# Two graph-attention layers on one core: first block reordered, ring shared by both layers and filled ahead of them

## The chip, the cores and the metric

The kernel runs on one core of one Trainium2 chip. The metric is the time of one execution on the device in microseconds; of the kernel before there are three runs.

## What is computed

A graph of 6250 nodes with 128 features and 206250 directed edges, sorted by destination; every edge has 64 attributes. `segment` stands for a sum or maximum over the edges of a destination node.

```python
h = maximum(layernorm(x), 0)
# layer 0: GATv2, 4 heads of 32, loops with the mean attribute added
xl, xr, ee = h @ Wl + bl, h @ Wr + br, attr @ We
score = sum_c(leaky_relu(xl[src] + xr[dst] + ee, 0.2) * att)
alpha = segment_softmax(score, dst)
out = segment_sum(alpha * xl[src], dst) + bias_out
x = x + relu(graph_norm(out))          # mean and variance over all nodes
h = maximum(layernorm(x), 0)
# layer 1: GAT, 8 heads of 16, loops added
xw = h @ W
e = leaky_relu((xw * att_src)[src] + (xw * att_dst)[dst], 0.2)
out = segment_sum(xw[src] * segment_softmax(e, dst), dst) + bias
x = x + relu(out)
```

## The kernel before

The program is a row of blocks with a barrier of all engines between two of them: `constants`, `prepare`, `edges` for layer 0, `middle`, `edges` for layer 1, `finish`.

**prepare** (L147 to L510) does two things. It makes the table of source rows (128 features and 4 partial scores, 132 floats a node) and stores it in HBM; the rows of the destinations (`xr`, L430) stay in SBUF. Nodes stand in 49 windows of 128. x comes in transposed (`xT`, L440), PE centres four windows at a time by one matmul (L464), ScalarE makes the relu and the square (L417, L420), PE the variance of each node (L472), then a window is projected on both weights at once (L479), and VectorE and ScalarE take the two halves out, scaled by one over the deviation (L362, L430). POOL stores the table in four parts (L239). The other thing are the tables of steps: VectorE counts, for each of 5 x 128 steps, which group of edges and which window it joins (L318), POOL fetches the destinations of those groups (L235), VectorE turns them into keys and compares neighbours (L368 to L389). Keys at the ends of rows go through HBM (L272 to L276), and so do the reset flags (L281) and their sums (L284, L287). PE and ScalarE turn keys and flags (L488, L437).

**edges** (L566 to L1174) goes through the 206250 edges in 538 groups of 3 tiles of 128. A step is a group together with a window (of 128 destinations) that it touches: 586 steps, in batches of 5, 118 of them. POOL (L679 to L702) issues for each tile one indirect DMA, a gather of the 128 source rows of its edges (L684), into a ring of 16 groups (`SLOTS`). Before it refills a slot it waits until VectorE has weighed the last step of the group that was there (`val_made`). After group g is issued, `land` waits for group g - 1 and announces it (L690). In layer 0 VectorE adds the gathered rows to the messages that PE has made (L975), weighs by the attention vector (L984), reduces to scores (L990); a maximum by destination is scanned (L1018 to L1073), ScalarE takes exponentials (L782, L784), VectorE weighs the rows (L1104), PE sums them by a one-hot matrix (L891), and VectorE adds that to the accumulator of the window (L1116). In layer 1 VectorE adds only scores (L1006). SP loads the reset flags, and in layer 0 the attributes. At its beginning VectorE clears the whole accumulator (L928), and ScalarE and PE wait for that (`prepared`). A batch's weighing lies one batch behind its scores, and its sums two.

**middle** (L1175 to L1630) adds the loops to layer 0, normalises over the graph, adds x, projects for layer 1 and stores the second table in four parts (L1285); POOL has added a bias to its rows (L1316). **finish** adds the loops to layer 1 and writes the output.

The order of work in each block is written out by hand, engine by engine. The diff touches `prepare`, `edges`, `middle`, `program` and `kernel`.

## Time and profile before

| what | us |
|---|---|
| median of 3 runs (lowest, highest) | 4383.13 (4381.75, 4385.6) |
| the profiled execution, its own time | 4375.91 |
| its span, from first to last instruction | 4374.1 |
| PE busy | 3331.4 (76%) |
| DVE (VectorE) busy | 3161.1 (72%) |
| POOL (GpSimd) busy | 3126.6 (71%) |
| ACT (ScalarE) busy | 2618.0 (60%) |

Busy shares are means over stages of different kinds. A row of a timeline reads: start in us, length in us, engine, line, operation, what it writes and reads, how many are merged; in brackets how long the engine stood idle before it and what ended that. A row of windows reads: stretch and its length, then for PE, PEld, DVE, ACT and POOL the busy time and the number of instructions, then the granted clock of TensorE as a share, the DMA engines' share and GB/s.

### The profile page before, as it was taken

How to read it: one execution, taken by the hardware profiler on the slowest of the kernel's cores; microseconds unless marked ns; L12 is line 12 of the kernel's file. 1: busy time of each engine (PE TensorE's matmuls, PEld its weight loads, DVE VectorE, ACT ScalarE, POOL GpSimd, SP SyncE). 2: the span in 40 equal slices, each digit the busy share in tenths (PEclk: the TensorE clock that was granted, in tenths of full speed). 3: DMA queues.
4: the chain of work that ended last, by engine and by line, in shares of the span. 5: the costliest groups of instructions: out<-in, count | busy, mean ns of one | idle time of the engine just before them, and what ended most of it. 6: DMA issues, size and time to landing. Idle time of an engine off the chain costs nothing. (4 is left out here: it accounts for less than half of the span.)

```text
span 4374.1 us, 102732 instructions
## 1 busy us (share of the span) xinstructions
PE 3331.4 (76%) x22344; PEld 2892.6 (66%) x22345; DVE 3161.1 (72%) x9790; ACT 2618.0 (60%) x7733; POOL 3126.6 (71%) x3299
## 2 busy tenths in 40 slices
PE   6899999999999999999746656666666666766664
PEld 4788888888888888888634555555555555555553
DVE  4888888888888888888865656556556556556556
ACT  3666666666666666666347666666666666666662
POOL 1777777777777777777517777777777777777774
PEclk8999999999999999999866777777777777677776
DMA  3544444444444444444333222222222222222223
GB/s 92 121 114 113 114 114 113 113 115 113 114 112 114 113 115 113 113 114 113 82 103 78 60 59 59 61 59 59 60 60 59 60 60 59 60 59 59 60 59 87
DMA packets 460838, 383.35 MB, mean 88 GB/s; under 512 B 306531, under 2 KB 405446, under 8 KB 460586
## 3 DMA queue, kind: packets, MB, share of 16 engines
q0 software_dynamic: 104464, 225.97, 23.3%
q1 hardware_dynamic: 349098, 148.72, 13.7%
q10 hardware_dynamic: 7024, 6.42, 0.5%
q14 instruction: 231, 1.89, 0.1%
q8 instruction: 21, 0.34, 0.0%
HBM read 366.67 MB, written 14.15 MB: 87 GB/s over the span
## 5 line engine op out<-in xcount | busy, mean ns | idle before, releaser
L684 POOL DMA_INDIRECT gat_rows<-table,src_k x1614 | 1531.7, 949 | 496.9 <-issue 467.4
L684 POOL DMA_INDIRECT gatv_rows<-table,src_k x1614 | 1526.6, 946 | 492.8 <-issue 467.2
L849 PE MATMUL gatv_msg<-we,gatv_attrT 128*128 128x132 f32 x3516 | 715.9, 286 | 19.2 <-issue 5.6
L891 PE MATMUL gatv_agg<-gatv_val,gatv_hot 128*128 128x201 f32 x3516 | 709.5, 338 | 24.1 <-DVE acc L1116 21.0
L891 PE MATMUL gat_agg<-gat_val,gat_hot 128*128 128x144 f32 x3516 | 692.5, 347 | 2.2 <-DVE acc L1116 2.2
L851 PE MATMUL gatv_msg<-xr,gatv_hotT 128*128 x3516 | 690.9, 279 | 0.0
L891 PEld LDWEIGHTS gat_agg<-gat_val,gat_hot 128*128 128x128 f32 x3516 | 625.1, 246 | 6.3 <-issue 3.1
L776 ACT ACTIVATE gat_hotT<-gat_hotT_ps 128x384 bf16<-128x384 f32 x586 | 281.2, 480 | 560.0 <-PE gat_hotT_ps L826 559.5
L758 ACT ACTIVATE gat_hot<-iota,gat_place 128x128 f32<-128x128 f32 x1758 | 573.5, 390 | 70.5 <-PE gat_agg L891 59.0
L891 PEld LDWEIGHTS gatv_agg<-gatv_val,gatv_hot 128*128 128x128 f32 x3516 | 586.3, 193 | 34.3 <-issue 32.8
L849 PEld LDWEIGHTS gatv_msg<-we,gatv_attrT 128*128 128x128 f32 x3516 | 536.0, 192 | 78.0 <-issue 74.0
L758 ACT ACTIVATE gatv_hot<-iota,gatv_place 128x128 f32<-128x128 f32 x1758 | 572.0, 390 | 17.3 <-DVE gatv_attrT L934 14.4
L776 ACT ACTIVATE gatv_hotT<-gatv_hotT_ps 128x384 f32<-128x384 f32 x586 | 286.5, 489 | 425.7 <-PE gatv_hotT_ps L826 412.3
L851 PEld LDWEIGHTS gatv_msg<-xr,gatv_hotT 128*128 128x128 f32 x3516 | 539.0, 192 | 0.0
L975 DVE TENSOR_TENSOR gatv_msg<-gatv_msg,gatv_rows 128x396 f32<-128x396 f32 x586 | 335.6, 573 | 203.4 <-POOLq L690 157.3
L826 PE MATMUL gat_hotT_ps<-ident,gat_hot 128*128 128x128 f32 x1758 | 403.0, 351 | 45.6 <-ACT gat_hot L765 23.4
L1006 DVE TENSOR_TENSOR gat_raw<-gat_raw,gat_rows 128x24 f32<-128x24 f32 x586 | 117.3, 200 | 436.8 <-POOLq L690 257.4
L861 PE MATMUL gat_mx<-ident,gat_score 128*120 128x128 f32 x118 | 49.5, 419 | 496.9 <-DVE gat_score L1011 496.9
L1116 DVE TENSOR_TENSOR acc<-gat_agg,acc 128x144 f32 x586 | 180.1, 307 | 287.1 <-PE gat_agg L891 273.2
L861 PEld LDWEIGHTS gat_mx<-ident,gat_score 128*120 128x120 f32 x118 | 20.1, 170 | 520.9 <-issue 520.9
L765 ACT ACTIVATE gatv_hot<-gatv_hot,ones 128x384 f32<-128x384 f32 x586 | 356.2, 608 | 0.1
L765 ACT ACTIVATE gat_hot<-gat_hot,ones 128x384 f32<-128x384 f32 x586 | 355.3, 606 | 0.1
(272 smaller groups left out, 5695.6 us busy)
## 6 DMA issues: line engine op xcount, KB each, us to landing
gatv_attrT<-in_attrT SPq DMA_DIRECT2D x586, 96.0 KB
gatv_val<-in_attr SPq DMA_DIRECT2D x586, 96.0 KB
gatv_rows<-table,src_k POOLq DMA_INDIRECT x1614
gat_rows<-table,src_k POOLq DMA_INDIRECT x1614
gat_res<-resets_r SPq DMA_DIRECT2D x118, 60.5 KB
gatv_res<-resets_r SPq DMA_DIRECT2D x118, 30.2 KB
own<-table SPq DMA_DIRECT2D x1, 3332.0 KB, 14.9
m_own<-table SPq DMA_DIRECT2D x7, 462.0 KB, 7.3
```

The source lines that it names most:

```text
L684: pool.indirect_dma_start(rows[:, at:at + RW], None, lay.table, bass.IndirectOffsetOnAxis(t.src_k[:, group * GS + j:group * GS + j + 1], 0 ...
L758: ins = act.activation(hot[b.slot][:, s, :], t.iota[:, :], ACT.Abs, bias=place[b.slot][:, s:s + 1])
L765: act.activation(part, part, ACT.Relu, scale=-1.0, bias=t.ones[:, 0:1]).then_inc(hot_made, 1)
L776: act.activation(hotT[step_slot(b, q)][:, :], hotT_ps[:, 0:GS * P], ACT.Copy).then_inc(hotT_made, 1)
L826: ins = pe.transpose(hotT_ps[:, j * P:(j + 1) * P], hot[b.slot][:, q * GS + j, :], t.ident[:, :])
L849: pe.matmul(out, attrT[q][:, j * P:(j + 1) * P], t.we[:, :, :].rearrange("k h r -> k (h r)"), start=True, stop=False)
L851: ins = pe.matmul(out, turned_hot[:, j * P:(j + 1) * P], dst, start=False, stop=True)
L861: pe.transpose(mx[0:HG, 0:P], score[c.slot][:, :, :].rearrange("p h g -> p (h g)"), t.ident[:, :]).then_inc(turned, 1)
L891: ins = pe.matmul(agg[q % 2][:, 0:VW], hot[c.slot][:, s, :], val[c.slot][:, s, :], start=j == 0, stop=j == GS - 1)
L975: dve.tensor_tensor(part, part, rows_of(need), ALU.add).then_inc(msg_added, 1)
L1006: dve.tensor_tensor(part, part, rows_of(need).rearrange("p (g h r) -> p g h r", h=H, r=R)[:, :, :, C], ALU.add).then_inc(joined, 1)
L1116: dve.tensor_tensor(a, agg[q % 2][:, 0:VW], a, ALU.add).then_inc(added, 1)
```

## The change

- **prepare** takes x by rows: partition p holds nodes 49p to 49p + 48. VectorE makes mean and variance with `bn_stats`, ScalarE normalises each window (scale and bias by partition), PE turns four windows, ScalarE puts them back into `hT` in the order of nodes, so that a window's columns there are 49 apart (`by_tile`). PE first projects all table rows, three windows to a bank (`rows`), then the rows of the destinations (`dst_rows`); both are taken out without a scale. Statistics, weights, counting and keys are interleaved with that in a new order.
- The keys at the ends of rows are shifted by PE with a matrix instead of going through HBM. The sums of resets are loaded back in the next block, behind its first loads.
- POOL issues the gathers of the first 6 groups (18) at the end of prepare, after the table is stored, and those of layer 1's first group (3) at the end of middle, after its table is stored. The ring is one tile for both layers; in prepare its free slots hold small tiles.
- The two tiles behind the last edge (of 1614) are not gathered.
- The accumulator is cleared in nine pieces, one in each of the first nine steps, and only the first rescaling waits for them.

```diff
-AHEAD = 5
+EARLY = 6
+FIRST_ROWS = 9
+CLEARS = 9
+PARTED = [(0, 2), (2, 5), (5, 8), (8, 13)]
+KEPT_TRIOS = [6, 11, 15, 17]
+NEXT = 1
+FULL = -(-EDGES // P)
...
+        spare = t.ring[:, EARLY * GS * RW:SLOTS * GS * RW]
+        by_tile = hT[:, :].rearrange("d (p w) -> d w p", w=WINDOWS)
...
         @block.gpsimd   # prepare
...
-            for a, b in STORES:
-                pool.wait_ge(staged, b)
-                pool.dma_start(lay.table[a * P:b * P, :].rearrange("(w p) d -> p w d", p=P), stage[:, a:b, :]).then_inc(stored, 16)
-            pool.wait_ge(stored, 16 * len(STORES))
+            at = 0
+            for i in KEPT_TRIOS:
+                to = trio(i - 1).stop
+                pool.wait_ge(staged, i)
+                pool.dma_start(lay.table.rearrange("(p w) d -> p w d", w=WINDOWS)[:, at:to, :], stage[:, at:to, :]).then_inc(stored, 16)
+                at = to
+            pool.wait_ge(src_in, 16)
+            pool.wait_ge(stored, 16 * len(KEPT_TRIOS))
+            for group in range(EARLY):
+                for j in range(GS):
+                    at = (group * GS + j) * RW
+                    pool.indirect_dma_start(t.ring[:, at:at + RW], None, lay.table,
+                                            bass.IndirectOffsetOnAxis(t.src_k[:, group * GS + j:group * GS + j + 1], 0)).then_inc(t.gathered0[group % 4], 16)
...
+            def statistics(g):
+                w = windows_of(g)
+                dve.wait_ge(x_in[g], 16)
+                for i in range(w.start, w.stop):
+                    dve.bn_stats(stats[:, i, :], x[:, i, :]).then_inc(counted_nodes, 1)
...
+            def gains(g):
+                w = windows_of(g)
+                dve.wait_ge(rooted, g + 1)
+                dve.reciprocal(std[:, w], std[:, w]).then_inc(inverted, 1)
...
+            def stage_rows(i):
+                w = trio(i)
+                k = len(w)
+                dve.wait_ge(made, i + 1)
+                dve.tensor_tensor(stage[:, w.start:w.stop, :], out[i % 3][:, 0:k * RW].rearrange("p (w r) -> p w r", r=RW),
+                                  bc(bias[:, :].unsqueeze(1), P, k, RW), ALU.add).then_inc(staged, 1)
...
-            count_steps()
+            count_ends()
+            statistics(0)
+            gains(0)
+            statistics(1)
             make_weights()
             keep_bias()
-            spreads(0)
+            gains(1)
+            statistics(2)
             stage_rows(0)
+            gains(2)
             stage_rows(1)
-            for c in range(KC):
-                make_keys(c)
+            count_step(0)
+            stage_rows(2)
+            count_step(1)
+            statistics(3)
+            stage_rows(3)
+            gains(3)
+            for c in range(2, KC):
+                count_step(c)
+                stage_rows(c + 2)
+            place_steps()
+            for i in range(KC + 2, 9):
+                stage_rows(i)
+            make_edge_weights()
+            for i in range(9, TRIOS):
+                stage_rows(i)
+                if i >= 12:
+                    make_keys(i - 12)
             compare()
-            stage_rows(2)
-            stage_rows(3)
-            spreads(1)
             compare_ends()
+            flag_lasts()
             sum_resets()
...
+            def keep_h(q):   # ScalarE
+                act.wait_ge(h_turned, q + 1)
+                k = len(quad(q))
+                act.activation(by_tile[:, quad(q).start:quad(q).stop, :], hT_ps[q % 2][:, 0:k * P].rearrange("d (w p) -> d w p", p=P),
+                               ACT.Copy).then_inc(hT_kept, 1)
...
+            for i in range(FIRST_ROWS):   # TensorE, after the last rows(i)
+                dst_rows(i)
+            pe.wait_ge(spread, 2)
             for i in range(KC):
                 turn(i)
-            for q in range(QUADS - AHEAD, QUADS):
-                rows(q)
+            shift_keys()
+            for i in range(FIRST_ROWS, TRIOS):
+                dst_rows(i)
             for i in range(KC, 2 * KC):
                 turn(i)
...
+            def tiles(group):   # edges, POOL
+
+                return min(GS, FULL - group * GS)
...
-                gather(group, slot, free)
+                if group >= early:
+                    gather(group, slot, free)
                 if group:
-                    land((group - 1) % SLOTS, (group - 1) // SLOTS)
+                    land(group - 1)
...
                 kit.retire(sp, t.over)
+                load(FIRST)
+                sp.wait_ge(t.sums_out, 32)
+                sp.dma_start(t.rsum_f, io.tab_f[0:1, :]).then_inc(t.rsums_in, 16)
+                sp.dma_start(t.rsum_b, io.tab_f[1:2, :]).then_inc(t.rsums_in, 16)
...
-            dve.memset(t.acc[:, :], 0.0).then_inc(prepared, 1)
...
+                    if b.no * NG + q < CLEARS:
+                        clear(b.no * NG + q)
...
+            pool.wait_ge(stored, 16 * len(STORES))   # middle, POOL
+            for j in range(NEXT * GS):
+                pool.indirect_dma_start(t.ring[:, j * RW1:(j + 1) * RW1], None, lay.table,
+                                        bass.IndirectOffsetOnAxis(t.src_k[:, j:j + 1], 0)).then_inc(t.gathered1[j // GS], 16)
```

## Rows read from the trace of the kernel before

**Rows 1.** The page, costliest groups: the gathers of layer 0 (busy, mean ns, idle before).

```profile
L684 POOL DMA_INDIRECT gatv_rows<-table,src_k x1614 | 1526.6, 946 | 492.8 <-issue 467.2
```

**Rows 2.** Busy time by stage: prepare, gathers, tail and middle, gathers.

```profile
0.00:104.39 104.39, 71.56 (x254) 49.31 (x255) 47.29 (x122) 40.98 (x90) 11.81 (x23) 0.87 0.39 95
104.39:2124.42 2020.03, 1866.99 (x13400) 1673.16 (x13400) 1762.13 (x5116) 1243.55 (x3747) 1527.19 (x1620) 0.98 0.48 113
2124.42:2290.32 165.90, 90.72 (x480) 78.02 (x478) 117.01 (x280) 57.20 (x140) 39.74 (x36) 0.69 0.33 83
2290.32:4318.82 2028.50, 1286.21 (x8137) 1078.49 (x8138) 1190.73 (x4187) 1271.58 (x3747) 1531.74 (x1614) 0.77 0.28 63
```

**Rows 3.** Timeline of POOL: edges of the two series of gathers.

```profile
104.37 0.19 POOL L670 MEMSET gatv_chain_r<- 1x128 f32 x1 [4.66 <-POOLq L151]
...
105.22 1.03 POOL L684 DMA_INDIRECT gatv_rows<-table,src_k  x1 [0.20 <-issue]
...
2123.48 0.94 POOL L684 DMA_INDIRECT gatv_rows<-table,src_k  x1 [0.30 <-issue]
...
2290.32 0.99 POOL L684 DMA_INDIRECT gat_rows<-table,src_k  x1 [0.16 <-issue]
```

**Rows 4.** Waits of POOL in layer 0: total, times, longest.

```profile
POOL gatv_rows L684 <- DVE gatv_val L1104: 20.1, 66, 0.3
```

**Rows 5.** Timeline: barrier, clearing, first weighings of layer 0; first of layer 1.

```profile
104.39 0.32 ACT L740 ACTIVATE gatv_place<-rel_k 128x15 f32<-128x15 bf16 x2 [1.65 <-PEq L151]
...
106.49 8.27 DVE L928 MEMSET acc<- 128x9849 f32 x1 [7.94 <-issue]
...
151.59 0.56 DVE L1104 TENSOR_TENSOR gatv_val<-gatv_rows,gatv_prob 128x384 f32<-128x384 f32 x1 [1.01 <-issue]
...
166.94 0.54 DVE L1104 TENSOR_TENSOR gatv_val<-gatv_rows,gatv_prob 128x384 f32<-128x384 f32 x1
...
2329.94 1.02 DVE L1104 TENSOR_TENSOR gat_val<-gat_rows,gat_prob 128x384 f32<-128x384 f32 x2 [1.08 <-ACT gat_prob L782]
```

**Rows 6.** Busy time: counting, weights, five keys; small operations of one spread in middle.

```profile
9.60:15.25 5.65, 4.04 (x12) 2.45 (x11) 5.35 (x22) 2.17 (x4) 3.46 (x4) 1.00 1.02 405
19.55:22.70 3.15, 3.15 (x11) 2.38 (x10) 2.76 (x11) 1.08 (x2) 0.00 (x0) 1.00 1.53 199
38.05:47.08 9.03, 2.77 (x16) 1.99 (x14) 8.65 (x21) 1.46 (x3) 0.00 (x0) 0.82 0.01 1
2246.23:2247.70 1.47, 0.00 (x0) 0.00 (x0) 1.05 (x7) 0.53 (x2) 0.00 (x0) 0.50 0.00 0
```

**Rows 7.** Timeline of VectorE in middle: statistics, eviction of three windows.

```profile
2232.36 0.88 DVE L1576 BATCH_NORM_STATS2 m_stats<-xr 128x6 f32<-128x128 f32 x4
...
2251.69 0.57 DVE L1602 TENSOR_TENSOR acc<-m_bank,m_std 128x408 f32<-128x408 f32 x1
```

**Rows 8.** Timeline of ScalarE in middle: normalising four windows, copying four turned ones.

```profile
2238.49 1.28 ACT L1423 ACTIVATE m_hn<-xr,m_nm 128x128 f32<-128x128 f32 x4 [1.16 <-DVE m_nm L1578]
2239.68 0.57 ACT L1429 ACTIVATE m_gT<-m_bank 128x512 f32<-128x512 f32 x1
```

**Rows 9.** DMA issues of prepare: times, KB each, median us to landing.

```profile
resets_r<-rx SPq DMA_DIRECT2D x3, 322.5 KB, 10.1
...
table<-stage POOLq DMA_DIRECT2D x1, 330.0 KB, 4.3
```

**Rows 10.** Timeline of VectorE: last gathered rows used in layer 0; in layer 1.

```profile
2128.00 0.58 DVE L975 TENSOR_TENSOR gatv_msg<-gatv_msg,gatv_rows 128x396 f32<-128x396 f32 x1 [2.39 <-POOLq L690]
...
4316.99 0.20 DVE L1006 TENSOR_TENSOR gat_raw<-gat_raw,gat_rows 128x24 f32<-128x24 f32 x1 [3.25 <-POOLq L690]
...
4328.37 0.20 DVE L1006 TENSOR_TENSOR gat_raw<-gat_raw,gat_rows 128x24 f32<-128x24 f32 x1 [0.38 <-DVE gat_raw L998]
```

**Rows 11.** Timeline of ScalarE in layer 1: exponentials, packed and strided.

```profile
4308.89 0.27 ACT L782 ACTIVATE gat_prob<-gat_dif 128x120 f32<-128x120 f32 x1 [4.12 <-DVE gat_dif L1080]
4309.10 0.39 ACT L784 ACTIVATE gat_val<-gat_dif 128x120 f32<-128x120 f32 x1
```

More of the change, by code:

```diff
@@ L173, in prepare @@
         rx = sb("rx", [P, KC, GE + 1])
-        last = sb("last", [P, KC, GE])
-        tail = sb("tail", [1, 2])
+        node, last = rx[:, :, 0:GE], inside
         sums = sb("sums", [P, 2, KC, GS])
-        xT = sb("xT", [P, NP])
+        x = sb("x_rows", [P, WINDOWS, D])
+        hn = [sb(f"hn{i}", [P, QUAD, D]) for i in range(2)]
         hT = sb("hT", [P, NP])
-        sq = [sb(f"sq{i}", [P, QUAD * P]) for i in range(2)]
-        cent = sb("cent", [P, P])
+        by_tile = hT[:, :].rearrange("d (p w) -> d w p", w=WINDOWS)
         both = sb("w0", [P, 2 * H, R])
@@ L326, in count_steps @@
                 step(dve.tensor_scalar(need[:, :], group_f[:, :], float(GROUPS - 1), 1.0, ALU.min, ALU.add), False)
[L327 to L328 removed]
+                step(dve.tensor_scalar(t.ends, ends_at[0:1, :], 1.0, None, ALU.add))
                 assert n[0] == FOUND
[L331 to L341 removed]
+            att_h = att[:, :].rearrange("p (h c) -> p h c", h=H)
@@ L383, in compare_ends, with flag_lasts @@
                 assert n[0] == RESET
+            def flag_lasts():
+                step(dve.tensor_scalar(last[:, :, :], rx[:, :, 1:GE + 1], 0.0, None, ALU.is_lt), False)
+                assert n[0] == FLAGGED
             def sum_resets():
@@ L466, in variance @@
-            def variance(q):
-                pe.wait_ge(squared, q + 1)
-                if q and q == TRIO[group_of(q)][0]:
-                    pe.wait_ge(var_kept, group_of(q))
-                for w in quad(q):
-                    at = (w - quad(q).start) * P
-                    pe.matmul(var_ps[:, w:w + 1], sq[q % 2][:, at:at + P], t.ones[:, 0:1], start=True, stop=True).then_inc(var_made, 1)
-            def rows(q):
-                for w in quad(q):
-                    if w >= 3:
-                        pe.wait_ge(staged, w - 2)
-                        pe.wait_ge(kept, w - 2)
-                    pe.matmul(out[w % 3][:, 0:2 * RW], hT[:, w * P:(w + 1) * P], both[:, :, :].rearrange("p h r -> p (h r)"),
-                              start=True, stop=True).then_inc(made, 1)
+                    pe.wait_ge(hT_kept, q - 1)
@@ new lines, in turn_h, with free, rows @@
+                for i, w in enumerate(quad(q)):
+                    ins = pe.transpose(hT_ps[q % 2][:, i * P:(i + 1) * P], hn[q % 2][:, i, :], t.ident[:, :])
+                ins.then_inc(h_turned, 1)
+            def free(n):
+                if n >= 3:
+                    if n - 3 < TRIOS:
+                        pe.wait_ge(staged, n - 2)
+                    else:
+                        pe.wait_ge(kept, n - 2 - TRIOS)
+            def rows(i):
+                pe.wait_ge(hT_kept, trio(i)[-1] // QUAD + 1)
+                free(i)
+                for k, w in enumerate(trio(i)):
+                    ins = pe.matmul(out[i % 3][:, k * RW:(k + 1) * RW], by_tile[:, w, :], both[:, 0:H, :].rearrange("p h r -> p (h r)"),
+                                    start=True, stop=True)
+                ins.then_inc(made, 1)
@@ L482, in turn, with dst_rows @@
+            def dst_rows(i):
+                n = TRIOS + i
+                free(n)
+                for k, w in enumerate(trio(i)):
+                    ins = pe.matmul(out[n % 3][:, k * RW:(k + 1) * RW], hT[:, w * P:(w + 1) * P], both[:, H:2 * H, :].rearrange("p h r -> p (h r)"),
+                                    start=True, stop=True)
+                ins.then_inc(made, 1)
             def turn(i):
@@ L489, in turn @@
                 ins.then_inc(turned_ready, 1)
-            pe.wait_ge(spread, 1)
-            for q in range(QUADS):
-                centre(q)
-                if q:
-                    variance(q - 1)
-                if q == AHEAD - 1:
-                    pe.wait_ge(weighed, WEIGHED)
-                    pe.matmul(out[2][:, 0:RW], t.ones[0:1, :], bl[0:1, :, :].rearrange("p h r -> p (h r)"),
-                              start=True, stop=True).then_inc(spread, 1)
-                    pe.wait_ge(spread, 3)
-                if q >= AHEAD:
-                    rows(q - AHEAD)
@@ new lines, in _ @@
+            turn_h(0)
+            turn_h(1)
+            pe.wait_ge(weighed, WEIGHED)
+            pe.matmul(turned[0][:, 0:RW], t.ones[0:1, :], bl[0:1, :, :].rearrange("p h r -> p (h r)"), start=True, stop=True).then_inc(spread, 1)
+            ready = 0
+            for q in range(1, QUADS):
+                if q > 1:
+                    turn_h(q)
+                while ready < TRIOS and trio(ready)[-1] < quad(q - 1).stop:
+                    rows(ready)
+                    ready += 1
+            for i in range(ready, TRIOS):
+                rows(i)
@@ L589, in edges @@
         place = [sb(f"place{i}", [P, G]) for i in range(RING)]
-        rows = sb("rows", [P, SLOTS * GS * RW])
+        rows = t.ring[:, 0:SLOTS * GS * RW]
         hot = [sb(f"hot{i}", [P, G, P]) for i in range(RING)]
@@ L624, in edges @@
         ENDS, INITS, GAPS = P, 3 * P, 3 * P + 8
-        gathered = [kit.sem(f"{lay.n}_gathered{i}", lasting=True) for i in range(4)]
+        gathered = t.gathered0 if edge else t.gathered1
+        early = EARLY if edge else NEXT
         landed = sem("landed")
@@ L681, in gather @@
                 settle(pool)
-                for j in range(GS):
+                for j in range(tiles(group)):
                     at = (slot * GS + j) * RW
@@ L1852 @@
     io.x = given("x")
-    io.xT = given("xT")
     io.src_cols = given("src_cols")
```

249 lines of the change are left out of this document (129 added, 120 removed).

## The prediction

> **What bounds the kernel now.** I read the costliest groups of the page first, then the busy time by stage, then the timeline of POOL at the edges of the stages, then who waits for whom. Each layer is fed by 1614 gathers of 128 rows that POOL issues. One takes 946 ns and 0.3 us pass before the next [rows 1], so the pitch is (1526.6 + 492.8) / 1614 = 1.251 us. The stages then add up to the whole span [rows 2]: 105 us until the first gather, 2019 us of gathers [rows 3], 166 us of tail and middle block, 2028 us of gathers, 55 us of end. POOL is hardly ever held inside a layer: its waits for the rows buffer are 66 of 0.3 us, no longer than its usual gap [rows 4]. So POOL's issue rate is the bound of both layers, and only what comes before its first gather, between its two series, or after the last one can be saved.
>
> VectorE, however, can become the bound for a moment. The ring holds 16 groups, and gather 49 (group 16) must wait until the first group has been weighed into gatv_val. Before, this gather was due at 105.22 + 48 x 1.249 = 165.2, and the first weighing ended at 152.15 [rows 3, 5]: 13 us of slack. The next batch of five steps followed after 15.35 us [rows 5], while its gathers take 2020 / 586 x 5 = 17.2 us, so compute that starts late catches up 1.9 us a batch.
>
> **The change part by part.** *First block, until the table is stored.* The centring matmuls, the variance matmuls and the per-window evictions go. x comes in by rows and VectorE makes the statistics; the key work and the second projection move behind the table rows. VectorE then has, up to the last staged rows: start at 9.6, where the counting begins [rows 6]; 49 bn_stats at 0.22 = 10.7 us; 17 evictions of three windows at 0.5 (the row has 0.57 for 408 elements; here they are 396, and successive ones overlap a little) = 8.5 [rows 7]; counting and placing of steps 5.65; weights 3.15; four of the five key groups at 9.03 / 5 = 7.2; four sets of small operations at 1.5 plus three more each, some 1.9, = 7.6 [rows 6]. That is 52.4. ScalarE normalises four windows in 1.28 us and copies the transposed four in 0.57 [rows 8], so 13 quads are 24 us; it starts at about 13.6 and is held twice while VectorE has weights or statistics to do (until about 21 and 36.5 by the same durations), which costs VectorE some 3.5 us of waits for the square roots. So rows are staged at about 56; before, POOL was done issuing its last store at 104.37 - 4.66 = 99.7 [rows 3]. The last store (four windows, 264 KB) lands as the 330 KB one did, in about 4 us [rows 9]: table ready at 60 instead of 102 to 103.
>
> *Until the block ends.* POOL issues 18 gathers: 60 + 18 x 1.25 = 82.5. Beside them VectorE finishes keys and comparison (1.8 + 3.5), and then waits for PE, which has nine groups of the second projection, five turns and the shift matmuls in its queue (about 1 us each while ScalarE empties them): the reset flags come at about 69. From there the resets' store needs two more issues and the 10.1 us of before [rows 9], and ScalarE ends at about 80. All of these come close to POOL's 82.5; none is far behind it. The barrier costs 1.65 us [rows 5]: block starts at **B = 84**, where it was 104.39. The sums come back in the next block, behind the first loads on SP's queue; ScalarE wants them only with the second batch, some 27 us later: nothing.
>
> *Start of the layer.* The 8.27 us memset stood ahead of everything on VectorE [rows 5]; now it is nine pieces of 0.92 us between the first nine steps. Eight of them come before the first weighing. The last three of these lie in the second batch, in which VectorE has everything to do (2.8 us); the five before them lie where it waits for messages and may be hidden in part, so between 2.8 and 7.4 us come back. I take 5.4, in the middle. The first weighing ended at 152.15 = block start + 47.8, so now at B + 44.9 = 128.9. POOL, six groups ahead, would want gather 49 at B + 0.85 + 30 x 1.249 = 122.3. So it now **stalls once, for 6.6 us**, and the gather that was issued at 165.2 is issued at 128.9: 36.3 us earlier. From there compute outruns the gathers, and no further stall is due.
>
> *Two tiles less.* They are the last two of a series. In the first layer the last step waits for exactly them: 2.39 us [rows 10]; that is saved, 2.4. In the second layer the last long wait (4316.99) is for the group before, and the last step's rows (4328.37) have no wait ahead of them [rows 10]: saves nothing.
>
> *Second layer's first group.* Its 3.75 us of gathers move ahead of the barrier, but POOL is the one that waits for the stores and then arrives last. The barrier moves back by what the layer saves: zero. Compute starts 3.75 us later and has 5.9 us less memset ahead of it; POOL's slack there is 20 us (gather 49 due at 2350.3 or later, the first weighing at 2329.94 [rows 5]): zero. Between -2 and +2.
>
> **Sum**: 36.3 + 2.4 + 0 = 38.7 us. The profiled execution took 4375.91 us (span 4374.10), and the median of the runs is 4383.13, 7.2 above it. Against its own time the sum gives 4337, against the median 4344.4; I say **4345**.
>
> **A rule that speaks against it.** Transposed rows are now written, and read as weights, with a stride of 49 floats. The nearest row: ScalarE's exponential of 120 elements takes 0.27 us packed and 0.39 with a stride of 17 floats [rows 11], 1 ns an element (another output memory is in that too, so it is an upper bound). For 13 copies of 512 that is up to 6.7 us on ScalarE, and, if the weight loads pay the same, 98 x 128 ns = 12.5 us on PE; the lower bound is nothing. The sum above takes nothing, since VectorE is the longest by some 10 us. The Trainium skill (SBUF — State Buffer, Door 1: The DMA port swizzle) says SBUF is read in lines of 16 bytes and each access that crosses to a new line pays: by that rule every one of these elements pays. The trace agrees for the strided exponential, and no row shows a strided weight load.
>
> A second one is smaller. The store of 330 KB took 4.3 us to land [rows 9], and I take 4 for 264 KB. The Trainium skill (DMA: Bandwidth & Descriptors, Anatomy of one DMA) gives 2.0 us plus bytes over 436 GB/s: 2.6 us for it, an estimate from that page, and a total 1.4 us lower.
>
> **Rivals.** (1) *The first block is longer*, by strided operands or because PE, whose matmuls start at its lower clock, or the second projection holds the flags. With the ring's stall the time moves one to one with B: B = 94 gives 4383.1 - (165.2 - 94 - 44.9) - 2.4 = 4354.4. For: four chains end within 3 us of each other by my sum, and any of them sets B. Chance 0.22. (2) *The lead is kept whole*: the memset pieces hide, weights land early, no stall: 165.2 - 122.3 + 2.4 = 45.3, so 4338. For: PE sets the pace of the first steps, VectorE has gaps there. Chance 0.15. (3) *Slower*: the pitch of the gathers rises, because their descriptors and rows now go to another place, and run beside the block's stores. The place is rows 1, the price 3206 gathers, the deciding point 38.7 / 3206 = 0.012 us a gather; at 0.02 more the time is 4345 + 64 = 4409. For: the second layer's pitch is already 1.257 against 1.251 [rows 2]. Against: it is the same instruction in both layers (946 ns) and kept its pitch beside the 8.27 us memset. Chance 0.03. (4) *The lead is lost*: another wait holds the block until about 120 or compute never catches up: 4375 to 4383. Against: the 15.35 us batch. Chance 0.04.
>
> **How the numbers follow.** The forecast has the remaining 0.56. Faster than 4374.3 (0.2%, 8.8 us, about what a measurement of this kernel can tell from no change) are the forecast and rivals 1 and 2: 0.93. Within 0.2% is rival 4: 0.04. Slower is rival 3: 0.03. Low end: B = 79 and the best case of the memset give 4337, less 3 for the spread of medians: 4334. High end: rival 1 with B at 100, some 4361 to 4362. The forecast's own range is 4339 to 4351.
>
> **What would show it.** Right: the last store of the table issued at 55 to 58; 18 gathers behind it; next block at 82 to 87; one gap of 5 to 8 us before gather 49; the wait of 2.39 us in the first layer's tail gone; the same 165 us between the two series, now with three gathers in it. Wrong: a block start later than 90 with ScalarE or PE as the last to arrive; several long waits of gatv_rows for gatv_val; a pitch other than 1.25; VectorE's waits for rows appearing only hundreds of us into the layer.

## The result, and the profile after

| | before | after |
|---|---|---|
| median of the runs, us | 4382.44 (4 runs, 4380.9 to 4385.6) | 4357.76 (4 runs, 4353.13 to 4360.57) |
| profiled execution, us (its span) | 4375.91 (4374.10) | 4358.33 (4356.5) |
| ratio of after to before | | 0.994, 95% interval 0.9925 to 0.9956 |

The change is worth 24.7 us between these medians, and 27.3 where the experiments ran (4374.9 to 4347.65). The forecast was 38.7. The two profiled executions differ by only 17.6, because that of before was 6.5 under its median and that of after at its own. So stage by stage the profiles are read against each other, and their sum against the medians.

The timeline of POOL in the kernel after, first block, start of the first layer and its end (start us, us, engine, line, operation, what it writes and reads, idle time before it and what ended that):

```profile
41.43 0.60 POOL L249 DMA_DIRECT2D table<-stage  x1
46.67 0.55 POOL L249 DMA_DIRECT2D table<-stage  x1 [4.64 <-DVE stage L391]
54.27 0.53 POOL L249 DMA_DIRECT2D table<-stage  x1 [7.04 <-DVE stage L391]
58.52 0.55 POOL L249 DMA_DIRECT2D table<-stage  x1 [3.72 <-DVE stage L391]
69.81 1.01 POOL L256 DMA_INDIRECT ring<-table,src_k  x1 [10.74 <-DMA table<-stage]
...
91.16 0.94 POOL L256 DMA_INDIRECT ring<-table,src_k  x1 [0.30 <-issue]
95.14 0.20 POOL L748 MEMSET gatv_chain_r<- 1x128 f32 x1 [3.04 <-POOLq L156]
...
96.84 0.95 POOL L766 DMA_INDIRECT ring<-table,src_k  x1 [1.06 <-issue]
...
138.12 0.95 POOL L766 DMA_INDIRECT ring<-table,src_k  x1 [3.96 <-DVE gatv_val L1204]
...
2099.02 0.94 POOL L766 DMA_INDIRECT ring<-table,src_k  x1 [0.31 <-issue]
2132.05 1.84 POOL L1396 TENSOR_TENSOR m_mean<-acc,m_rc 128x448 f32<-128x448 f32 x2 [32.08 <-issue]
```

Read it against [rows 3]. The last store is issued at 58.5, where the forecast had 55 to 58, but the first gather waits 10.7 us for it to land. 18 gathers, a barrier of 5.7 us from the last to the next, 30 more, and then one stall of 3.96 us ahead of gather 49: 138.12, where it was 165.29. That is 27.2 us of lead, about what the medians gain. At gather 1612 (2099.02) it is 22.0 in this pair of profiles.

The DMA issues of the same kernel from 40 to 62 us (KB each, us from issue to landing), which answer to [rows 9]:

```profile
table<-stage POOLq DMA_DIRECT2D x1, 1188.0 KB, 11.6
table<-stage POOLq DMA_DIRECT2D x1, 990.0 KB, 19.0
table<-stage POOLq DMA_DIRECT2D x1, 792.0 KB, 12.8
table<-stage POOLq DMA_DIRECT2D x1, 264.0 KB, 10.5
...
tab_i<-group_i SPq DMA_DIRECT2D x1, 2.5 KB, 11.7
tab_i<-win_i SPq DMA_DIRECT2D x1, 2.5 KB, 16.6
tab_n<-need SPq DMA_DIRECT2D x1, 1.2 KB, 22.0
```

264 KB take 10.5 us where 330 KB took 4.3 before. At the same time SyncE's three stores of the step tables are under way: 640 elements each, every one a descriptor of its own. How the page splits the time of the DMA engines between the two queues from 46 to 64 us (packets, MB, share of 16 engines; q0 carries POOL's stores, q1 SyncE's):

```profile
q0 software_dynamic: 174, 1.18, 94.8%
q1 hardware_dynamic: 1778, 0.01, 8.7%
```

The small packets take little time by themselves. It is the rows' own packets that last longer beside them.

VectorE at the start of the first layer, answering to [rows 5]:

```profile
108.24 0.58 DVE L1068 TENSOR_TENSOR gatv_msg<-gatv_msg,ring 128x396 f32<-128x396 f32 x1 [8.22 <-PE gatv_msg L945]
...
112.53 0.97 DVE L1182 MEMSET acc<- 128x1095 f32 x1 [0.18 <-issue]
...
136.80 0.56 DVE L1204 TENSOR_TENSOR gatv_val<-ring,gatv_prob 128x384 f32<-128x384 f32 x1
```

It waits 8.2 us for the first message (as it did before), 1.9 for the second, and has hardly a gap after that: each of the eight pieces of the clear before the first weighing stands in its path with 0.97 us and 0.18 ahead of it.

### The profile page after: what moved, and what is told of

It reads as the page before. It is cut to its first block and busy times, and to the rows that moved or that the text cites. A ratio compares the mean times of both kernels' runs of the same rounds, so it can differ in the third digit from the quotient of the medians.

```text
span 4356.5 us, 102831 instructions
## 1 busy us (share of the span) xinstructions
PE 3300.3 (76%) x22379; PEld 2877.7 (66%) x22380; DVE 3164.6 (73%) x9853; ACT 2624.8 (60%) x7737; POOL 3128.3 (72%) x3298
## 5 line engine op out<-in xcount | busy, mean ns | idle before, releaser
L766 POOL DMA_INDIRECT ring<-table,src_k x3203 | 3041.4, 950 | 987.8 <-issue 931.6
L985 PE MATMUL gatv_agg<-gatv_val,gatv_hot 128*128 128x201 f32 x3516 | 707.6, 337 | 24.7 <-DVE acc L1216 22.4
L1068 DVE TENSOR_TENSOR gatv_msg<-gatv_msg,ring 128x396 f32<-128x396 f32 x586 | 335.5, 572 | 192.4 <-POOLq L773 143.9
L1099 DVE TENSOR_TENSOR gat_raw<-gat_raw,ring 128x24 f32<-128x24 f32 x586 | 117.5, 201 | 443.3 <-POOLq L773 265.1
L920 PE MATMUL gat_hotT_ps<-ident,gat_hot 128*128 128x128 f32 x1758 | 398.4, 348 | 42.2 <-ACT gat_hot L859 23.7
L1204 DVE TENSOR_TENSOR gat_val<-ring,gat_prob 128x384 f32<-128x384 f32 x586 | 316.6, 540 | 35.8 <-ACT gat_prob L876 31.9
## 6 DMA issues: line engine op xcount, KB each, us to landing
gatv_res<-resets_r SPq DMA_DIRECT2D x118, 30.2 KB
```

What stands on the lines that cost most here:

```text
L766: pool.indirect_dma_start(rows[:, at:at + RW], None, lay.table, bass.IndirectOffsetOnAxis(t.src_k[:, group * GS + j:group * GS + j + 1], 0 ...
L920: ins = pe.transpose(hotT_ps[:, j * P:(j + 1) * P], hot[b.slot][:, q * GS + j, :], t.ident[:, :])
L985: ins = pe.matmul(agg[q % 2][:, 0:VW], hot[c.slot][:, s, :], val[c.slot][:, s, :], start=j == 0, stop=j == GS - 1)
L1068: dve.tensor_tensor(part, part, rows_of(need), ALU.add).then_inc(msg_added, 1)
L1099: dve.tensor_tensor(part, part, rows_of(need).rearrange("p (g h r) -> p g h r", h=H, r=R)[:, :, :, C], ALU.add).then_inc(joined, 1)
L1204: dve.tensor_tensor(val[c.slot][:, part, 0:RW].rearrange("p g (h r) -> p g h r", r=R)[:, :, :, 0:C], rows_of(need).rearrange("p (g h r) -> ...
```

## Experiments

Each kernel was run five times, in three groups, each group beside the kernel before, whose medians there were 4374.4, 4374.9 and 4374.8. Of the results, gather 49 (the time of its issue) tells more than the median, whose runs spread over 3 to 10 us. Four profiles of kernels that are the same up to gather 49 have it at 136.85 to 138.12, so a difference of less than 1.4 us there tells nothing. Gather numbers count from 1 in each layer.

| kernel | gather 1 | gather 49 | median | ratio to before (95%) |
|---|---|---|---|---|
| changed kernel again | 69.52 | 136.85 | 4347.65 | 0.9939 (0.9926 to 0.9953) |
| small tables stored last | 61.45 | 138.37 | 4347.2 | 0.9935 (0.9921 to 0.9948) |
| 4 groups early | 69.65 | 133.24 | 4341.34 | 0.9924 (0.991 to 0.9937) |
| two tiles fetched | 70.04 | 137.94 | 4348.07 | 0.9938 (0.9924 to 0.9951) |
| no group in the middle block | 69.97 | 137.82 | 4344.69 | 0.9932 (0.9918 to 0.9945) |
| tables turned | 61.73 | 129.79 | 4341.62 | 0.9924 (0.991 to 0.9937) |
| tables turned, 4 early | 61.88 | 127.71 | 4335.7 | 0.9914 (0.99 to 0.9927) |
| the same, none in the middle | 61.45 | 129.15 | 4335.62 | 0.9912 (0.9898 to 0.9926) |
| clear in the pause | 69.81 | 134.56 | 4347.0 | 0.9937 (0.9923 to 0.9951) |
| packed transposed rows | 69.33 | 137.19 | 4345.86 | 0.9935 (0.9921 to 0.9948) |
| none early | 82.33 | 142.43 | 4350.56 | 0.9943 (0.9929 to 0.9957) |
| tables turned, clear in the pause | 61.77 | 127.51 | 4339.18 | 0.9918 (0.9904 to 0.9931) |

**The base again.**

> The changed kernel as it is, as the base of this group on the same chip. Every theory expects 0.9944 of the kernel before, within 0.0015; its profile shows how far the pitch of the gathers and the two tails vary with nothing changed: first gather at 69.8, gather 49 at 138.1, from gather 1612 to the middle block's first work 30 to 35 us by the clock granted there.

Measured: 0.9939; gather 49 at 136.85, 1.3 earlier than in the first profile. From gather 49 to gather 1612 it took 2091.60 - 136.85 = 1954.8 us here, 1960.9 in the first profile of the same kernel, and 1955.7 in that of before. So the pitch of the gathers varies by 4 ns (6 us a layer) between executions of one kernel. That is the whole of the lead that seemed to melt from 27.2 to 22.0 within the first layer, and no part of the change. Over all fourteen profiles this stretch takes 1954.7 to 1956.9 us in ten and 1958.8 to 1960.9 in four (the first of the changed kernel, small tables last, two tiles fetched, clear in the pause), and these four are also the longest in the second layer. In this pair of profiles gather 49 holds 28.4 of the 32.8 us between the two spans; 3.0 more arise between the layers.

**Small tables stored last.**

```diff
                 sp.wait_ge(vec, FOUND)
+                sp.wait_ge(stored, 16 * len(KEPT_TRIOS))
                 sp.dma_start(io.tab_i[0, :].rearrange("(c p) -> p c", p=P), group_i[:, :]).then_inc(tabs_out, 16)
...
-                sp.wait_ge(tabs_out, 48)
-                for row, table in ((t.groups, io.tab_i[0:1, :]), (t.wins, io.tab_i[1:2, :]), (t.need, io.tab_n[0:1, :])):
-                    sp.dma_start(row, table).then_inc(tabs_in, 16)
...
+            sp.wait_ge(tabs_out, 48)
+            for row, table in ((t.groups, io.tab_i[0:1, :]), (t.wins, io.tab_i[1:2, :]), (t.need, io.tab_n[0:1, :])):
+                sp.dma_start(row, table).then_inc(tabs_in, 16)
             sp.wait_ge(rows_out, 16 * GS)
```

> The changed kernel with one thing moved: SyncE issues the three small element-by-element stores of the step tables (tab_i twice, tab_n) only after the four stores of the node table have landed, and loads them back after the resets' stores. Theory A (the small stores, 1920 descriptors of 2 or 4 bytes, hold the same DMA engines and delay the node table): the last store of rows, which landed 10.5 us after its issue, lands 4 to 5 us after it; the first gather is issued at 63 to 65 instead of 69.8. The small stores then end at about 63 + 22 = 85 and their loads at 88, near the 92 to 95 at which the block ends now, so the time is 0 to 4 us less than the changed kernel's 4357.8. Theory B (the rows' own stores are slow, by size and layout, whatever else runs): the first gather stays at 69 to 70 and the time is the same or up to 5 us more. The decisive number is the time from issue to landing of the last store of rows.

Its DMA issues in the same stretch:

```profile
table<-stage POOLq DMA_DIRECT2D x1, 1188.0 KB, 5.2
table<-stage POOLq DMA_DIRECT2D x1, 990.0 KB, 4.0
table<-stage POOLq DMA_DIRECT2D x1, 792.0 KB, 3.6
table<-stage POOLq DMA_DIRECT2D x1, 264.0 KB, 2.3
```

And the stretch from 46 to 64 us of the changed kernel, then of this one (busy time of each engine, granted clock, busy share of the DMA engines, GB/s):

```profile
46.00:64.00 18.00, 15.41 (x88) 14.82 (x89) 15.23 (x29) 8.02 (x16) 1.63 (x3) 0.91 1.03 66
```

```profile
46.00:64.00 18.00, 15.40 (x90) 14.81 (x90) 15.07 (x29) 7.93 (x16) 3.88 (x5) 0.91 0.37 117
```

Theory A: every store lands two to five times sooner, the first gather comes at 61.45. The DMA engines had been full with 66 GB/s; with the scattered elements issued only at 60.75 they move 117 with a third of their time. The time does not follow, because the small stores now hold up what comes next. SyncE loads the tables back last (89.4 to 91.4), and TensorE and ScalarE are late too: ScalarE's last copies end at 91.6, where they ended at 78.8. From 64 to 82 us the DMA engines are at 0.91 of their time with 21 GB/s; in the run of the next paragraph, without small stores, it is 0.64 with 107.

```profile
64.00:82.00 18.00, 10.87 (x64) 9.85 (x62) 6.25 (x7) 5.77 (x9) 13.65 (x15) 0.72 0.91 21
```

```profile
87.71 3.87 ACT L487 ACTIVATE last_k<-turned 128x384 bf16<-128x384 f32 x5 [0.36 <-PE turned L550]
```

The block ends at 95.7, and gather 49 stands at 138.4. The cause of the late landing is shown. Issuing the small stores later gains nothing here; the next run has none. What TensorE and ScalarE lack in that stretch is not shown: 7.5 us of ScalarE's waits are put down to "remote".

The Trainium skill (DMA: Bandwidth & Descriptors, Anatomy of one DMA) gives 2.0 us plus bytes over 436 GB/s: 4.8, 4.3, 3.9 and 2.6 us for these four stores, estimates from that page. This run agrees within 0.4 us; the changed kernel, with its 10.5 to 19.0, does not: the formula has no term for other traffic. The Trainium skill, on the same page (DMA: Bandwidth & Descriptors, Issuing engines are not separate DMA queues), says that DMAs of all issuing engines interleave on the same 16 DMA engines. The two windows agree: SyncE's stores slow POOL's.

**Tables turned**: TensorE transposes the step tables before they are stored, so that 15 descriptors of 256 or 512 bytes do what 1920 of 2 or 4 bytes did.

```diff
-                sp.dma_start(io.tab_i[0, :].rearrange("(c p) -> p c", p=P), group_i[:, :]).then_inc(tabs_out, 16)
-                sp.dma_start(io.tab_i[1, :].rearrange("(c p) -> p c", p=P), win_i[:, :]).then_inc(tabs_out, 16)
-                sp.dma_start(io.tab_n[0, :].rearrange("(c p) -> p c", p=P), need[:, :]).then_inc(tabs_out, 16)
+                sp.dma_start(io.tab_i.rearrange("t (c p) -> (t c) p", p=P), tab_rows[:, :]).then_inc(tabs_out, 16)
+                sp.dma_start(io.tab_n.rearrange("t (c p) -> (t c) p", p=P), need[:, :]).then_inc(tabs_out, 16)
...
+                step(dve.tensor_copy(tab_rows[:, :], turned[1][0:2 * KC, 0:P]), False)
+                step(dve.tensor_scalar(need[:, :], turned[1][0:KC, 0:P], float(GROUPS - 1), 1.0, ALU.min, ALU.add), False)
...
+                        pe.transpose(turned[1][0:2 * KC, 0:P], both_f[:, :], t.ident[:, :]).then_inc(tables_turned, 1)
```

> The changed kernel with the step tables turned by TensorE to rows of 128 before they are stored: 15 descriptors of 256 or 512 bytes in two stores take the place of 1920 of 2 or 4 bytes in three. Theory A (the small descriptors delay the rows' stores): the last store lands 2.3 to 3 us after its issue, the first gather is at 61.5 (8.3 earlier), the block ends at 87 instead of 95 because SyncE is free as well, gather 49 is then due at 130 and the first weighing is at 87 + 42 = 129.4: issued at 130, 8 us earlier than in the changed kernel, 4349 to 4351 on the chip of the first result, or a ratio of 0.9925 to the kernel before. Theory B (only the order on the queue mattered): no difference from the changed kernel.

Measured: landings of 5.6, 4.1, 3.6 and 2.3 us, first gather at 61.73, block start at 87.67, gather 49 at 129.79 behind a stall of 3.29: 7.1 us before the base, and 6.0 in the median. Each number is within 1 us of theory A's. Against the kernel before gather 49 is 35.5 us earlier and the median 33.3 less (4374.9 to 4341.62): this is the forecast's kernel with its failed step mended, where the forecast had 36.3 and 38.7. (The two profiled executions are 39.0 apart.)

**Four groups early** (EARLY = 4, in the changed kernel and with the tables turned), and **none** (EARLY = 0).

> The changed kernel with 4 groups (12 gathers) instead of 6 ahead of the barrier. Theory A (what sets gather 49 is the later of two: POOL's own count, 69.8 + 48 x 1.25 + 4.4 for the barrier = 134.2, and the first weighing, block start + 42.2): POOL is last at the barrier by 13 us now, so the block starts 7.5 us earlier, at 87.7, the first weighing is at about 130, gather 49 has no stall and is issued at 134 instead of 138.1: 4 us less, some 4353.8. Theory B (the first steps' compute needs the rows that the early gathers bring, so a smaller lead delays the first weighing by as much as the block starts earlier): gather 49 stays at 138 and the time at 4358. Theory C (the block is held by another engine at about 92): the block starts at 92 to 95, time as now or a little more.

> As the kernel before it, with 4 groups instead of 6 ahead of the barrier. Theory A (the later of POOL's count and the first weighing sets gather 49): POOL is done at 61.5 + 15 = 76.5, ScalarE and TensorE at 78.8 become the last, the block starts at 80 to 82, the first weighing is at 124, POOL's own count gives 61.5 + 60 + 4.6 = 126: gather 49 at 126 to 127, no stall, 7 us before the same kernel with the scattered tables (133.2). Theory B (the second projection and the resets hold the block at 84 or later): gather 49 at 128 to 130.

> The changed kernel with no gather ahead of the first barrier. It tells what the shorter first block brings by itself and what the early gathers add. Theory A (ScalarE and TensorE end the block at 78.8, SyncE's stores of the resets soon behind): the block starts at 80 to 82, the first gather at 82 to 83, gather 49 at 142 to 143 by POOL's own count, no stall: 4 to 5 us more than the changed kernel (138.1), 9 more than with four groups ahead (133.2). Theory B (the first weighing waits for rows that then come late, as gather 15 is needed before it): the first weighing moves to 130 or later, still ahead of gather 49, the same time.

POOL with four groups early in the changed kernel, then with the tables turned as well:

```profile
83.47 0.94 POOL L256 DMA_INDIRECT ring<-table,src_k  x1 [0.30 <-issue]
87.19 0.19 POOL L748 MEMSET gatv_chain_r<- 1x128 f32 x1 [2.77 <-POOLq L156]
...
133.24 0.94 POOL L766 DMA_INDIRECT ring<-table,src_k  x1 [0.30 <-issue]
```

```profile
76.38 0.94 POOL L257 DMA_INDIRECT ring<-table,src_k  x1 [0.30 <-issue]
81.66 0.19 POOL L756 MEMSET gatv_chain_r<- 1x128 f32 x1 [4.33 <-POOLq L156]
...
127.71 0.94 POOL L774 DMA_INDIRECT ring<-table,src_k  x1 [0.30 <-issue]
```

Four early groups in place of six give an earlier gather 49, as theory A had it: no stall is left, and it stands where POOL's own count puts it. None early: block start at 81.5, gather 49 at 142.43. So the shorter first block alone is worth 22.9 us at gather 49, six early groups add 4.3 to 5.6 (by the two profiles) of which a stall has already taken its part, four add 9.2. With tables turned and four early, gather 49 is at 127.71, and at 129.15 in a second profile with the same first block, where 126 to 127 was expected. The gain over the kernel before is 39.2 us (4374.9 to 4335.7). That this is near the forecast's 38.7 is chance: the forecast had six groups and a stall.

**Clear in the pause**: one memset behind the copy of wide_att, where VectorE waits 8.2 us, alone and with the tables turned.

```diff
                 dve.wait_ge(spread_att, 1)
+                clear(0)
...
-                    if b.no * NG + q < CLEARS:
-                        clear(b.no * NG + q)
```

> The changed kernel with the nine pieces that clear the accumulators put back into one memset, but at the place where VectorE waits 8.2 us for TensorE's first message (behind wide_att), not ahead of the padding as before. Theory A (each piece ahead of the first weighing costs its 0.97 us and the 0.18 us of pause before it, since VectorE is full from the second step on): the eight pieces give back 9.2 us, one memset of 8.3 us fits into the pause of 8.2: first weighing ends at about 128.3 instead of 137.4, no stall, gather 49 at 134.2 by POOL's own count: 4 us less than the changed kernel. Theory B (the pieces were mostly hidden, as the forecast had it, and TensorE sets the pace of the first steps): first weighing at 134 or later, gather 49 at 135 to 138.

> Both together: the step tables turned by TensorE, six groups ahead of the barrier, and one memset in VectorE's pause. Theory A: first gather at 61.7, block start at 87.7, first weighing at about 87.7 + 33 = 121, gather 49 by POOL's own count at 61.7 + 60 + 4.2 = 125.9: 2 us before the run with four groups (127.7) and 12 before the changed kernel; ratio to the kernel before 0.991, some 4334 where the kernel before takes 4375. Theory B (another stall comes in place of the removed one): gather 49 at 128 or later.

VectorE and POOL in the first of them:

```profile
102.04 8.27 DVE L1024 MEMSET acc<- 128x9849 f32 x1 [2.12 <-issue]
...
131.70 0.56 DVE L1205 TENSOR_TENSOR gatv_val<-ring,gatv_prob 128x384 f32<-128x384 f32 x1 [1.01 <-ACT gatv_prob L876]
```

```profile
134.56 0.95 POOL L766 DMA_INDIRECT ring<-table,src_k  x1 [0.50 <-issue]
```

The stall is gone and gather 49 comes at 134.56, as theory A had it, but the first weighing ends at 132.3, not 128.3: with VectorE relieved, waits for TensorE and ScalarE take part of the place. It ends 37.2 us after the block's start, and 42.2 with the pieces. The median moved by 0.65 us against the base where 2.3 was due from gather 49: not resolved. With the tables turned gather 49 is at 127.5, not 125.9, without a stall; the barrier's pause (6.3 us from gather 18 to 19) and a first gather of 2.0 took 1.6 us more than I had counted, and the median is 4339.18 where some 4334 was expected. Two ways lead to the same 127.5 to 127.7, POOL's own count from a first gather at 61.8; their medians, in different groups, are 3.5 us apart, which gather 49 does not explain.

**Packed transposed rows** (the second table's rows then belong to other nodes).

```diff
-        by_tile = hT[:, :].rearrange("d (p w) -> d w p", w=WINDOWS)
+        by_tile = hT[:, :].rearrange("d (w p) -> d w p", w=WINDOWS)
```

> The changed kernel with the transposed rows kept packed by tile instead of with a stride of 49 elements, written so by ScalarE and read so by TensorE for the first table; the nodes that the second projection then takes are others, so the second table's rows belong to other nodes; every instruction and size is as before. Theory A (the stride costs both engines): the copy of 512 elements goes from 1.06 to about 0.57 us, the projection of three windows from 1.5 or more to 0.94, rows are staged 1 to 4 us before 57.9, the first gather as much before 69.8, or less if the landing of the stores is set by the small stores. Theory B (VectorE sets the time of the rows): rows staged within 0.5 us of 57.9, though the two engines' instructions are shorter.

Groups of the first block, changed kernel and then packed (busy us, mean ns; idle before):

```profile
L532 PE MATMUL out<-w,hT 128*128 128x132 f32 x98 | 24.7, 407 | 3.4 <-DVE stage L391 3.2
L540 PE MATMUL out<-w,hT 128*128 128x132 f32 x98 | 13.7, 303 | 2.6 <-DVE stage L391 2.6
L475 ACT ACTIVATE hT<-hT_ps 128x512 f32<-128x512 f32 x12 | 12.8, 1068 | 2.6 <-PE hT_ps L517 2.6
```

```profile
L532 PE MATMUL out<-w,hT 128*128 128x132 f32 x98 | 17.4, 331 | 4.6 <-DVE stage L391 4.6
L540 PE MATMUL out<-w,hT 128*128 128x132 f32 x98 | 17.9, 362 | 3.3 <-DVE stage L391 3.3
L475 ACT ACTIVATE hT<-hT_ps 128x512 f32<-128x512 f32 x12 | 7.0, 582 | 2.4 <-PE hT_ps L517 2.4
```

The stride costs ScalarE 0.49 us a copy (5.8 us in all) and TensorE 7.3 us in the first projection (L532). The second projection (L540) has the same instructions in both and takes 4.2 us more in the packed kernel: from 48 to 54 us TensorE is busy for 2.97 us instead of 5.80, and from 54 to 60 its granted clock is 0.53 instead of 0.85. The last rows are written at 54.9 instead of 58.0, yet the first gather moves by 0.2 only (69.33 against 69.52): the store, issued earlier, takes 13.1 us to land. Theory A for the engines, and the small stores set the end.

**Two tiles fetched** (FULL = GROUPS * GS) and **no group in the middle block** (NEXT = 0).

> The changed kernel with the last two tiles of each layer, which have no edges, fetched again. The forecast of the prediction: 2.4 us more in the first layer's tail, nothing in the second: 4360.2. The rival, read from the trace after: from gather 1612 to POOL's first work of the middle block it is 33.0 us with the tiles left out and was 33.4 with them, so the tail is bound by TensorE and VectorE as soon as the rows are there, and the tiles are worth 0.4 us: the same time, 4358, with a wait of about 2.4 us for rows before the last step of the first layer.

> The changed kernel with no group of the second layer fetched in the middle block. The forecast: nothing, since POOL is the one that waits for the stores and arrives last; the barrier comes 3.75 us earlier and gather 4 of the second layer at the same time: 4356 to 4360. The rival: with the barrier earlier the first steps of the second layer also start earlier, or POOL's pause at the barrier (2 to 4 us between gathers 3 and 4 now) falls away from the series: 2 to 4 us less. The other side: the pause between the stores' landing and the first gather grows by the barrier's 2 us: 2 us more.

> As the kernel before it, with no group of the second layer fetched in the middle block. From the run that left only this group out: from the middle block's last stage write to gather 4 of the second layer it is 12.5 us with the group fetched there and 11.4 without. Theory A: 1.1 us less here too. Theory B (that difference was chance): within 0.3 us of 12.5.

From gather 1612 to the middle block's first work, busy times and the granted clock (the last three columns are clock, DMA share, GB/s): before; changed kernel; small tables last; four early.

```profile
2120.98:2154.39 33.41, 20.95 (x110) 17.11 (x108) 25.81 (x82) 2.76 (x13) 2.84 (x4) 0.93 0.14 27
```

```profile
2099.02:2132.05 33.03, 22.78 (x112) 18.28 (x110) 26.05 (x83) 2.76 (x13) 0.95 (x2) 0.87 0.09 22
```

```profile
2098.35:2128.59 30.24, 19.58 (x110) 15.56 (x108) 25.59 (x82) 2.76 (x13) 0.95 (x1) 0.97 0.11 27
```

```profile
2089.07:2124.30 35.23, 26.10 (x118) 21.56 (x116) 26.40 (x83) 2.76 (x13) 0.94 (x1) 0.79 0.09 21
```

With the tiles left out this tail takes 30.2 to 35.2 us. In the last three of these rows it follows TensorE's granted clock, a mean of its two levels, 1.2 and 2.4 GHz, with TensorE busy for 20 to 26 us of the stretch; but other profiles without the tiles have 32.6 us at 0.92 (clear in the pause), 31.5 at 0.93 (the base again) and 30.4 at 0.89 (packed), and with the tiles fetched again it is 32.8 at 0.92. So the whole tail can't price the tiles. VectorE's wait ahead of the last step can, with the tiles fetched again and then without (the base again):

```profile
2103.41 0.58 DVE L1068 TENSOR_TENSOR gatv_msg<-gatv_msg,ring 128x396 f32<-128x396 f32 x1 [1.58 <-POOLq L773]
```

```profile
2097.04 0.57 DVE L1068 TENSOR_TENSOR gatv_msg<-gatv_msg,ring 128x396 f32<-128x396 f32 x1
```

The wait of 1.6 us is there with the tiles and gone without, and from this instruction to the middle block's first work on VectorE it takes 22.6 us in both. From gather 1612 to it is 6.7 us with the tiles, and 5.4 without (4.7 with tables turned and four early). The tiles are worth 1.2 to 2 us, of the 2.4 forecast and more than the rival's 0.4. The medians (4348.07 and 4347.65, in different groups) can't tell so little.

The middle block's end in the changed kernel, and without the group fetched there:

```profile
2265.64 0.99 POOL L1421 DMA_INDIRECT ring<-table,src_k  x1 [4.58 <-DMA table<-acc]
...
2271.13 0.30 POOL L748 MEMSET gat_chain_r<- 1x256 f32 x1 [1.99 <-POOLq L1284]
...
2272.09 0.95 POOL L766 DMA_INDIRECT ring<-table,src_k  x1 [0.16 <-issue]
```

```profile
2256.73 0.30 POOL L748 MEMSET gat_chain_r<- 1x256 f32 x1 [5.17 <-POOLq L1284]
...
2257.69 0.99 POOL L766 DMA_INDIRECT ring<-table,src_k  x1 [0.17 <-issue]
...
2261.49 0.94 POOL L766 DMA_INDIRECT ring<-table,src_k  x1 [0.30 <-issue]
```

From the block's first work on POOL to gather 4 of the second layer it is 140.0 us with the group (2132.05 to 2272.09) and 137.0 without (2124.53 to 2261.49), and the same in the pair with tables turned (2113.19 to 2253.22, 2114.44 to 2251.40). That both pairs agree tells little: the eleven profiles of the changed kernel and its variants with the group have 138.4 to 141.1, the base again 138.6. About 2 us of the difference lie ahead of the last stage write on VectorE, in code that is the same in all: up to there it is 125.3 to 128.2 us with the group (125.6 in the base again) and 125.5 in both without. From the last stage write on it is 12.5 to 13.7 with the group and 11.4 in both without: a loss of 1.0 to 2.3 us, for the barrier's pause now stands behind three gathers. (The kernel before, without the group but with another block after it, has 12.95.) The group fetched early brings nothing and seems to be a small loss; two profiles without it are few. The last pair's medians are equal (4335.7, 4335.62), since there gather 49 came 1.4 us later.

## Why the forecast was right in kind and wrong in size

The step that failed is the landing of the table's last store. The small stores that it overlooked are 8.1 of the 11.2 us by which the block starts late (first gather at 69.8, and at 61.7 with tables turned). The measured 4357.76 lies outside the forecast's own 4339 to 4351 and near the time of rival 1, whose causes did not set it: with packed rows the first gather moves by 0.2 us only, and ScalarE is done 13 us before POOL. That the wider range holds the time is in part luck.

- **Rows staged at 56, last store issued at 55 to 58**: 58.0 and 58.5, 2 us late. The stride, taken as nothing, is 3.1 us of it (packed, the rows are staged at 54.9); it cost 5.8 us on ScalarE and 7.3 on TensorE, bounded at up to 6.7 and 12.5. The rest of the sum was 1 us too long.
- **"The last store lands as the 330 KB one did, in about 4 us: table ready at 60"**: this is the step that failed. It landed 10.5 us after its issue, and the first gather was at 69.8. The price was read from a row in which nothing else was on the DMA engines; the change had moved the step tables' 1920-element stores from 15.3 to 41.7 us, into the rows' stores. SyncE issues them, when VectorE's counting is done, and the prediction never costed them once the counting was moved. With them out of the way, the table is ready at 61.5 to 61.9.
- **Block start at B = 84**: 95.2. Of the 11.2 missing, 9.8 are the later first gather (8.1 by the small stores, 1.7 otherwise) and the rest a barrier of 3 us where 1.65 was taken. Flags at 69 and ScalarE's end at 80 were right (70.1 and 78.8). It is rival 1's time (B = 94) by another cause: the rival's sum for B = 94 was 4354.4. With the step mended (tables turned) B is 87.7: 1.7 us from the first gather at 61.7, 1.3 from the barrier, the rest from the gathers.
- **First weighing at B + 44.9**: it ended at B + 42.2, and gather 49 was issued at B + 43.0. The 5.4 us taken for the eight pieces was about right, and "hidden in part" too: from the first message to the end of the first weighing it is 24.3 us before (127.85 to 152.15) and 29.1 after, so they cost 4.8 us of the 9.2 that they occupy. What the forecast missed is a pause of 2.1 us that VectorE makes ahead of the wide memset: before, it began at 106.49, 2.1 us after the block [rows 5]; moved into the pause it again has 2.12 ahead of it. It went with the memset, so 10.4 us left the path and not 8.3 (first message at B + 23.5 before, at B + 13.1 after). **A stall of 6.6 us**: 3.96. Right in kind and place; it is shorter since the weighing ended 2.7 us earlier against B, and POOL's first gather behind the barrier came at B + 1.7, not + 0.85.
- **Gather 49 earlier by 36.3**: 27.2, and 28.4 in the second profile. The missing 9.1 are 11.2 for B, less 2.0 for the weighing.
- **2.4 for the two tiles**: 1.2 to 2, within a tail that varies by 5. **Second layer's group, 0 (-2 to +2)**: a loss of 1.0 to 2.3.
- **Rival 3, a higher pitch**: not seen; 1954.8 us for 1563 gathers against 1955.7 before. A pair of single profiles would have shown 5 us either way.
- **Slips in the sums**, none over 2 us: the pitch before is 1.251, not 1.249 (gather 49 at 165.29); the middle of 2.8 and 7.4 is 5.1, not 5.4; B = 100 gives 4360.4, not 4361 to 4362.

## What to carry to other kernels

A transfer's duration from a trace holds for what ran beside it there: when a change brings a store forward, list every DMA of all queues that will be in flight with it, and count descriptors, not bytes. A lead given to a producer is worth no more than the consumer's first release allows: compare the two times at the first slot that is used again, and take the number of early items at which they meet. Where gains are a few us in four thousand, read fixed points (a numbered gather) in the profiles, for the pitch alone moves the total by as much; and look at several profiles of the same code before a difference of 1 to 3 us is given a cause.

## What was not expected of the hardware

- 1920 descriptors of 2 or 4 bytes, 6.2 KB in all, stretched bulk stores from 2.3 to 5.6 us to 10.5 to 19.0. The DMA engines stood at a share of 1.03 with 66 GB/s for 18 us, and 8.7% of their time was booked to the small descriptors' queue.
- Issued behind the bulk stores, they were taken up within 46 to 64 us, and the DMA engines then stood at 0.91 with 21 GB/s for the next 18 us.
- The pitch of one and the same indirect gather differs by 4 ns in 1.25 us between executions of the same kernel, for a whole layer.
- VectorE paused 2.1 us ahead of the memset of 128 x 9849 in each of the three kernels that have it in the first layer (before, and both with the clear in the pause), and 0.18 us ahead of each piece of 128 x 1095; why is open.
